# Two node stages of a GNN kernel: small steps of layer norm over four groups, a Relu on ScalarE in elu, an output bias on TensorE

### Which function is being tuned?

```python
edge_index = jnp.stack([src, dst])
x = _layernorm(x + L0(x, edge_index, ...), axis=-1)
x = _layernorm(x + L1(x, edge_index, edge_attr_2, ...), axis=-1)

def L0(x, ...):                       # message passing, mean over edges
    m = relu(concat([x[src], x[dst]]) @ W_msg + b_msg)
    agg = segment_sum(m, dst) / maximum(cnt, 1)
    h = concat([x, agg]) @ W_upd + b_upd
    h = where(h >= 0, h, prelu_a * h)
    return (h - mean) * rsqrt(var + BN_EPS) * gamma + beta     # batch norm over nodes

def L1(x, ...):                       # GATv2, 4 heads of 32
    h = elu(x @ w_in + b_in)
    x_l, x_r = h @ w_l + b_l, h @ w_r + b_r
    z = leaky_relu(x_l[src] + x_r[dst] + e_feat, 0.2)          # edges and self loops
    alpha = einsum(z, att)                                     # per head
    a = softmax of alpha over the edges of one dst
    agg = segment_sum(x_l[src] * a, dst)
    return elu(agg + bias_conv) @ w_out + b_out
```

### What does the change do?

In both stages layer norm's mean and variance are put together from the raw statistics of four groups at once: the aggregation (four instructions a group) and the thirteen small steps on 4 columns a group become eighteen steps on 16 columns for every four groups. For this the loads and stores get four buffers and the residual eight, and the lags behind layer norm grow. In elu, `max(x + b - 1, -1)` on VectorE becomes `Relu(x + b)` on ScalarE, and the missing -1 goes into the biases behind it (`bz`, `bc`, `bout`) once, in the first stage. In the last stage the output bias, added to x1 by GpSimd before, is added by a bf16 matmul of ones with three bf16 parts of the bias into the projection's PSUM. In the middle stage the projections to x_l and x_r become one matmul of 256 columns for each tile, with one function that copies both out. The order of the functions in every engine's list is new. Before the middle stage the semaphores of the stages before are cleared and freed, with a barrier of all engines.

```diff
+def run_ring(eng, stages, groups, ring=RING):
+
+    deepest = max(lag for _, lag in stages)
+    first, last = -(-deepest // ring) + 1, groups // ring
+
+    def step(i, u, least, most):
+        for stage, lag in stages:
+            if least <= lag <= most:
+                stage(i + (u - lag) // ring, (u - lag) % ring)
+    for g in range(ring * first):
+        step(g // ring, g % ring, 0, g)
+    with eng.Fori(first, last) as i:
+        for u in range(ring):
+            step(i, u, 0, deepest)
+    for g in range(ring * last, groups + deepest):
+        step(g // ring, g % ring, g - groups + 1, deepest)
+
...
-def norm_stages(nc, dve, gate, src, src_ready, stats, mv, tiny, stat_sb, mv_sb, step, used, done):
-
-
+def norm_batches(nc, dve, src, src_ready, stats, tiny, stat_sb, step, used, done, groups):
...
+    links = 18
+
+    def slots(u):
+        half = u // BATCH
+        return slice(half * BATCH * TILES, (half + 1) * BATCH * TILES)
...
-    def aggregate(i, u):
-        g = i * 2 + u
-        dve.wait_ge(stat_sb, g + 1)
-        need(dve, done, g - 1)
-        dve.sem_inc(gate, 1)
-        for k in range(TILES):
-            last = nc.vector.bn_aggr(mv[u][:, k, :], stats[:, k, :])
-        last.then_inc(mv_sb, 1)
-
     def link(n):
         def stage(i, u):
-            g = i * 2 + u
-            y, shift, t = (tiny[u][:, j, :] for j in range(3))
+            if u % BATCH == BATCH - 1:
+                small_step(n, i, u)
+            elif isinstance(i, int) and i * ROUND + u == groups - 1 and n == links - 1:
+                for m in range(links):
+                    small_step(m, i, u)
+
+        def small_step(n, i, u):
+            g, b = i * ROUND + u, i * 2 + u // BATCH
+            y, shift, total, t, diff, v = (tiny[:, j, slots(u)] for j in range(6))
+            mean_a, spread_a, mean_b, spread_b = (stats[:, slots(u), j] for j in (1, 2, 4, 5))
             if n == 0:
-                dve.wait_ge(mv_sb, g + 1)
-                need(dve, used, g - 1)
+                dve.wait_ge(stat_sb, g + 1)
+                need(dve, used, (b - 1) * BATCH)
+                nc.vector.tensor_tensor(diff, mean_a, mean_b, ALU.subtract).then_inc(step, 1)
+                return
+            if n > 2:
+                dve.wait_ge(step, b * links + n)
+            if n == 1:
+                ins = nc.vector.tensor_tensor(v, spread_a, spread_b, ALU.add)
+            elif n == 2:
+                ins = nc.vector.tensor_tensor(total, mean_a, mean_b, ALU.add)
+            elif n == 3:
+                ins = nc.vector.scalar_tensor_tensor(diff, diff, 0.25, diff, ALU.mult, ALU.mult)
+            elif n == 4:
+                ins = nc.vector.scalar_tensor_tensor(v, v, 1.0 / D, diff, ALU.mult, ALU.add)
+            elif n == links - 1:
+                nc.vector.scalar_tensor_tensor(shift, total, -0.5, y, ALU.mult, ALU.mult).then_inc(step, 1)
+                dve.wait_ge(step, (b + 1) * links)
+                dve.sem_inc(done, 1)
+                return
             else:
-                dve.wait_ge(step, g * (LN_LINKS - 1) + n)
-            steps = inv_sqrt_steps(nc, y, mv[u][:, :, 1], t)
-            if n < len(steps):
-                steps[n]().then_inc(step, 1)
-            else:
-                nc.vector.scalar_tensor_tensor(shift, mv[u][:, :, 0], -1.0, y, ALU.mult, ALU.mult).then_inc(done, 1)
+                ins = inv_sqrt_steps(nc, y, v, t)[n - 5]()
+            ins.then_inc(step, 1)
         return stage
-    return [stat(k) for k in range(TILES)], aggregate, [link(n) for n in range(LN_LINKS)]
+    return [stat(k) for k in range(TILES)], [link(n) for n in range(links)]
 
 
...
+        def release(kept=()):
+
+            nc.clear_and_free_semaphores([s for s in held if s not in kept])
+            held[:] = list(kept)
+            nc.all_engine_barrier()
...
                 dve.sem_inc(mean_sb, 1)
                 dve.wait_ge(mean_ps, 1)
                 nc.vector.tensor_scalar(emean[:, :], ps[0:2, 0:1], 1.0 / n_edges, None, ALU.mult).then_inc(mean_sb, 1)
+                dve.sem_inc(fold_sb, 1)
+                dve.wait_ge(fold_ps, 1)
+                chain(nc.vector.tensor_copy(fold[:, :], ps_f[:, 0:2]))
                 chain(nc.vector.tensor_tensor(bz, bl, br, ALU.add))
-                chain(nc.vector.tensor_scalar(binm1, bin_, -1.0, None, ALU.add))
+                chain(nc.vector.tensor_tensor(bz, bz, fold[:, 0:1], ALU.subtract))
+                chain(nc.vector.tensor_tensor(bz, bz, fold[:, 1:2], ALU.subtract))
                 chain(nc.vector.tensor_tensor(bc, bconv, bl, ALU.add))
-                chain(nc.vector.tensor_scalar(bcm1, bc, -1.0, None, ALU.add))
+                chain(nc.vector.tensor_tensor(bc, bc, fold[:, 0:1], ALU.subtract))
+                chain(nc.vector.tensor_tensor(bout[:, :], bout[:, :], ps_f[:, P:2 * P], ALU.subtract))
+                chain(nc.vector.memset(bo16[:, :, :], 0.0))
+                for part, row in enumerate((0, 32, 64)):
+                    chain(nc.vector.tensor_copy(bopart[:, :], bout[:, :]))
+                    chain(nc.vector.tensor_copy(bo16[row:row + 1, :, :], bopart[row:row + 1, :].unsqueeze(1).broadcast_to([1, TILES, D])))
+                    if part < 2:
+                        chain(nc.vector.tensor_tensor(bout[:, :], bout[:, :], bopart[:, :], ALU.subtract))
                 chain(nc.vector.tensor_tensor(wsum[:, :], wlr[:, 0, :], wlr[:, 1, :], ALU.add))
...
@@ -762,207 +838,194 @@
                 chain(nc.vector.tensor_tensor(bn_shift, bet, bn_shift, ALU.subtract))
 
 
...
-                run_stages(sp, [(load, 0), (store_x1, 4), (store_lr, 7)], GROUPS)
-                for u in range(2):
+                    sp.dma_start(group_rows(xl_t, g, ROW3), xl[v][:, :, :]).then_inc(st_l[v], 16)
+                run_ring(sp, [(load, 0), (store_x1, 11), (store_lr, 15)], GROUPS, ROUND)
...
             def _(pool):
                 def normalise(i, u):
-                    g = i * 2 + u
-                    need(pool, nrm, g + 1, gate)
-                    need(pool, st_x1[u], i * 16, gate)
-                    need(pool, x1t_ps, g - 1, gate)
-                    for k in range(TILES):
-                        last = nc.gpsimd.tensor_scalar(x1[u][:, k, :], r[u][:, k, :], tiny[u][:, 0, k:k + 1],
-                                                       tiny[u][:, 1, k:k + 1], ALU.mult, ALU.add)
+                    g, v, b = i * ROUND + u, u % RING, i * 2 + u // BATCH
+                    need(pool, nrm, b + 1, gate)
+                    need(pool, st_x1[v], b * 16, gate)
+                    need(pool, x1t_ps, g - RING + 1, gate)
+                    for k in range(TILES):
+                        col = u * TILES + k
+                        last = nc.gpsimd.tensor_scalar(x1[v][:, k, :], r[u][:, k, :], tiny[:, 0, col:col + 1], tiny[:, 1, col:col + 1],
+                                                       ALU.mult, ALU.add)
                     last.then_inc(x1_sb, 1)
-                run_stages(pool, [(normalise, 0)], GROUPS)
+                run_ring(pool, [(normalise, 0)], GROUPS, ROUND)
 
             @block.tensor
...
             def _(pe):
                 def turn_y(i, u):
-                    g = i * 2 + u
+                    g = i * ROUND + u
                     pe.wait_ge(yt, g + 1)
...
-                def left(i, u):
-                    g = i * 2 + u
+                    nc.tensor.matmul(ps_z[:, :], wsum[:, :], el[u % 2][:, :], start=True, stop=True).then_inc(z_ps, 1)
+
+                def left_right(i, u):
+                    g = i * ROUND + u
                     need(pe, l_sb, g)
-                    for k in range(TILES):
-                        last = nc.tensor.matmul(ps_l[:, k * D:(k + 1) * D], el[u][:, k * P:(k + 1) * P], wlr[:, 0, :],
+                    need(pe, r2_sb, g)
+                    for k in range(TILES):
+                        last = nc.tensor.matmul(ps_lr[:, k, :], el[u % 2][:, k * P:(k + 1) * P], wlr[:, :, :].rearrange("p j d -> p (j d)"),
                                                 start=True, stop=True)
-                    last.then_inc(l_ps, 1)
-
-                def right(i, u):
-                    g = i * 2 + u
-                    need(pe, r2_sb, g)
-                    for k in range(TILES):
-                        last = nc.tensor.matmul(ps_r[:, k * D:(k + 1) * D], el[u][:, k * P:(k + 1) * P], wlr[:, 1, :],
-                                                start=True, stop=True)
-                    last.then_inc(r_ps, 1)
+                    last.then_inc(lr_ps, 1)
 
...
-                run_stages(pe, [(turn_y, 1), (self_scores, 5), (scores, 6), (left, 5), (turn_x1, 3), (right, 5), (hidden, 3)], GROUPS)
+                run_ring(pe, [(turn_y, 0), (self_scores, 11), (hidden, 9), (scores, 12), (turn_x1, 8), (left_right, 11)], GROUPS, ROUND)
 
             @block.scalar
             def _(act):
                 def batch_norm(i, u):
-                    g = i * 2 + u
```

(185 more changed lines are left out.)

213 lines of the change are left out of this document (100 added, 113 removed).

### Where does the old version spend its time?

The page is one execution under the profiler, slowest core; times in us unless marked ns, Lnnn a source line. Parts: engine busy times, 40 slices in busy tenths (PEclk is TensorE's granted clock), DMA queues, the critical chain, the costliest instruction groups (busy, mean ns, idle before and its releaser), DMA issues. The chain is left out here.

```text
span 4273.5 us, 86878 instructions
## 1 busy us (share of the span) xinstructions
PE 3418.7 (80%) x17350; PEld 2603.2 (61%) x17350; DVE 2728.7 (64%) x9778; ACT 1223.9 (29%) x3039; POOL 2503.4 (59%) x3341
## 2 busy tenths in 40 slices
PE   0788889888887996999998988898888886666665
PEld 0566666666665664777776666666666654565655
DVE  1334334343333667888885676666667665999999
ACT  0111111111112444666662111111211111333333
POOL 0566666666664222333335777777777776666665
PEclk9877777787777998999996676766666776777777
DMA  9544444454444895666664444444444443444444
GB/s 257 169 137 146 136 144 138 141 146 137 139 143 127 293 290 186 217 216 221 216 207 134 116 117 113 116 112 113 115 116 117 112 114 93 163 159 160 160 159 132
DMA packets 557287, 665.11 MB, mean 156 GB/s; under 512 B 69555, under 2 KB 325008, under 8 KB 557234
## 3 DMA queue, kind: packets, MB, share of 16 engines
q1 hardware_dynamic: 445842, 527.34, 40.0%
q0 software_dynamic: 58016, 111.44, 9.5%
q10 hardware_dynamic: 53376, 25.77, 2.2%
HBM read 445.97 MB, written 237.84 MB: 160 GB/s over the span
## 5 line engine op out<-in xcount | busy, mean ns | idle before, releaser
L1051 POOL DMA_INDIRECT gl<-xl,gidxa x392 | 434.2, 1108 | 185.2 <-issue 101.2
L1064 POOL DMA_INDIRECT sums<-osuma,sidxa x392 | 427.9, 1092 | 195.6 <-issue 188.4
L514 POOL DMA_INDIRECT sums<-osum,sidx x392 | 392.7, 1002 | 248.1 <-issue 175.7
L499 POOL DMA_INDIRECT xe<-in_x,gidx x392 | 383.0, 977 | 173.2 <-issue 89.3
L825 POOL TENSOR_SCALAR x<-r,ty 128x128 f32<-128x128 f32 x392 | 229.2, 597 | 379.6 <-DVE ty L166 379.6
L645 DVE RECIPROCAL rcnt<-ps_a 128x1 f32<-128x1 f32 x392 | 65.5, 167 | 460.9 <-ACT carry L598 459.4
L1093 PE MATMUL psa_z<-picka,xwa 128*128 128x128 f32 x1568 | 353.7, 370 | 0.0
L1347 PE MATMUL ps_o<-wout,el 128*128 128x128 f32 x784 | 153.8, 357 | 229.9 <-DVE el L1410 229.9
L1093 PEld LDWEIGHTS psa_z<-picka,xwa 128*128 128x128 f32 x1568 | 320.1, 284 | 0.0
L1133 PE MATMUL psa_a<-pay,samea 128*128 128x132 f32 x784 | 238.2, 397 | 90.0 <-ACT osuma L1162 90.0
L542 PE MATMUL ps_x<-pick,xw 128*128 128x128 f32 x1568 | 301.7, 371 | 1.6 <-DVE pick L623 1.6
(11 more groups left out here) (196 smaller groups left out, 8792.6 us busy)
## 6 DMA issues: line engine op xcount, KB each, us to landing
xw<-in_x SPq DMA_DIRECT2D x392, 128.0 KB
xn<-in_x SPq DMA_DIRECT2D x196, 256.0 KB, 3.0
x<-x SPq DMA_DIRECT2D x196, 256.0 KB, 3.0
xwa<-xr SPq DMA_DIRECT2D x392, 128.0 KB
sums<-blank SPq DMA_DIRECT2D x98, 272.0 KB
sn<-sums SPq DMA_DIRECT2D x98, 272.0 KB, 2.7
xl<-xlo SPq DMA_DIRECT2D x98, 264.0 KB, 3.0
ln<-xl SPq DMA_DIRECT2D x98, 264.0 KB, 2.9
```

Of the source, the lines that this page charges most:

```text
L499: pool.indirect_dma_start(out=xe[u][:, k, :], out_offset=None, in_=x, in_offset=bass.IndirectOffsetOnAxis(ap=gidx[u][:, 0, k:k + 1], axis= ...
L514: pool.indirect_dma_start(out=sums0, out_offset=bass.IndirectOffsetOnAxis(ap=sidx[u][:, k:k + 1], axis=0), in_=osum[u][:, k, :], in_offset ...
L1051: pool.indirect_dma_start(out=gl[u][:, k, :], out_offset=None, in_=xl_t, in_offset=bass.IndirectOffsetOnAxis(ap=gidx[u][:, 0, k:k + 1], ax ...
L1064: pool.indirect_dma_start(out=sums1, out_offset=bass.IndirectOffsetOnAxis(ap=sidx[u][:, k:k + 1], axis=0), in_=osum[u][:, k, :], in_offset ...
```

### What were the times without the change?

| what | value |
|---|---|
| time, median of 3 runs | 4277.52 us (4267.19 to 4293.67) |
| span of the profiled execution | 4273.5 us |
| busy over the span | PE 80%, DVE 64%, POOL 59%, ACT 29% |
| middle node stage, stretch 1900 to 2200 us | busy of 300 us: PE 285.0, DVE 257.8, ACT 193.6, POOL 117.9; granted clock 1.00 |
| last node stage, stretch 3600 to 4000 us | busy of 400 us: PE 254.4, DVE 385.0, ACT 141.2, POOL 279.8; granted clock 0.78 |

### What happened to the run time?

New time over old: 1.010, so slower.

With the change the kernel takes 4322.55 us, median of 4 runs (4315.21 to 4325.47), against 4280.87 us for the kernel before (4267.19 to 4293.67). The ratio is 1.010, with a 95% interval of 1.0076 to 1.0124: one per cent slower.

The account below looks back on a forecast made before the run. The prediction took TensorE's wait on ScalarE to pace the middle stage and the residual's buffer loop the last one. From 4277 us, +130 middle, -105 last and +10 small terms gave 4312 us, range 4240 to 4400.

Parts of the forecast that it names:

- +130 forecast: Middle node stage: +110 us from TensorE's new wait of about 1.9 us a step, perhaps +20 from a dropping clock.
- the cheaper steps at the ends: Middle node stage: some 80 us of cheaper steps at both ends, beside about 87 full steps.
- the rival forecast: TensorE keeps full clock, last stage falls to VectorE's 4.7 us: -190 against +110, 4200 us; faster by over 1%: 0.14.

### Why was the prediction right, and where its terms were off?

The forecast was 4312 us, slower by some 0.7%, as the sum of a loss in the middle node stage, a nearly equal gain in the last one, and 10 us at the start. Measured were 4322.55 us, 1.0% above the kernel before.

**The main cause of the outcome: a new wait in the middle stage.** The changed lists put turn_y at the head of TensorE's step and give it the same lag as batch_norm (before, it came one step later), which heads ScalarE's step. (turn_y is TensorE's transpose of batch norm's result.) ScalarE ends its step with the two copies of left_right's result, and left_right, the projection to x_l and x_r, ends TensorE's. So TensorE's last work of a step and its first of the next are tied through three ScalarE operations, and it waits 1.87 us in a step of 7.26 us; before, a step took 6.03 us on the mean. The forecast had this loop. The stage grew from 614 to 762 us, +148 us, while the whole span grew by 40. With turn_y moved behind turn_x1 and nothing else changed, the stage took 563 us and the kernel 4110.63 us against 4266.21 us for the kernel before on the same chip: a ratio of 0.963 where the change as made has 1.010. That one place in a list is worth 4.7% of the time of before.

**It is not ScalarE's load.** The change gives ScalarE a Relu of 0.68 us a group. With the Relu cut to 4 columns the kernel took 1.0085 times the time of before, inside the interval of the change itself (1.0076 to 1.0124), and the step stayed 7.26 us: ScalarE just waited longer for left_right. The Trainium skill, "Perfetto Trace Analysis", section "Optimization Strategies", advises for a matmul engine that idles to "optimize those engines that are blocking the critical path"; here ScalarE is the engine that TensorE waits for, and taking the Relu from it gave nothing, because the Relu lay beside the path that TensorE waits for.

**The size of the loss.** The step was put at 5.5 + 1.9 = 7.4 us; it is 7.26. The drop of TensorE's clock was put at "perhaps" 20 us, from no row; 15 of the 85 full steps, from one batch norm's start to the next, took 8.9 to 10.8 us, in sum 36 us more than at 7.26 us each. In those steps the granted clock was 0.68 to 0.81, in the other 70 it was 1.00. The clock's term is thus 16 us short of what was measured, and the whole sum 18: +130 forecast, +148 measured. The step's 0.14 us, 12 us over 85 steps, came back in the cheaper steps at the ends, which took about as much longer than forecast (an estimate: 107 us beside the 85 full steps' 655, where the forecast leaves 95).

The merged projection was put at nothing, because it moves as many columns as the two before. That term was wrong, by a little: for a group the two took 1.14 + 1.06 us, the merged one takes 1.89, so TensorE's own work fell by 0.3 us a group. In the kernel before:

```profile
1907.71 1.14 PE L864 MATMUL ps_l<-wlr,el 128*128 128x128 f32 x8
...
1909.42 1.06 PE L872 MATMUL ps_r<-wlr,el 128*128 128x128 f32 x8
```

**The last stage: the right sum from a loop that is only part of it.** Forecast was a loop of 5.5 us, in which the residual waits for a buffer that normalise (layer norm's last step, on ScalarE) frees; the stage was to lose 115 us by it and give 10 back in a longer drain, and it lost 104. The loop is there: the residual waits for normalise, and with the join of GpSimd's two products cut to one of them the steps took 4.9 to 5.2 us with that wait in each. So the loop is 5.0 us, not 5.5. The mean step is 5.57 us because in every second step the join comes too late and the exponential waits for it: that join starts only when GpSimd's last product is there, behind some 3 us in which TensorE stood still, and takes 2.5 to 3.8 us, partly or wholly at half clock, where the join of the short step between takes 1.95 to 2.2 us at full clock. What a faster GpSimd would change there was not tested. The forecast weighed neither the join nor its clock in this stage. The drain did not grow: from the last exponential to the end it was 20.2 us before and 19.9 after. That the stage's sum came out right is therefore luck: a loop put half a microsecond too long stood in for a wait that was left out. With the join halved the kernel took 0.9966 times the time of before, and with normalise as one operation 0.9957 (that run's clock rose as well); each took some 61 us off the stage.

**What VectorE gave.** Its busy time fell from 513 to 315 us in the middle stage and from 646 to 369 us in the last one. The last stage was its own, 96% busy, and became shorter. Its work there was put at 4.7 us a group as the floor of the rival forecast; its busy time is 3.8 us a group (369 us over 98), and with normalise as one operation single steps took 4.3 us. The middle stage was TensorE's, and gained only once TensorE no longer waited: 614 us before, 563 with turn_y moved. Of these 51 us some 30 are the merged projection (an estimate, 0.3 us over 98 groups), not VectorE's; the rest was not separated. The small steps show why batching pays: in the middle stage one took 0.15 to 0.17 us on 4 columns before (medians by line), and takes 0.16 to 0.18 us on 16 columns. The Trainium skill, "Perfetto Trace Analysis", section "Optimizing Scalar/DVE Operations", says that each instruction carries an overhead, and that grouping into larger operations can help if the engine is saturated. These times agree with the first half. The second fits, but is not shown by itself: the last stage, where VectorE was 96% busy, gained, and the middle stage, where it was busy 86% and TensorE 95% of a stretch, was not limited by it. How much of the last stage's gain comes from the batched steps, from the Relu and from the bias on TensorE was not separated.

**The small terms.** The bias folding and the clearing of semaphores were put at 10 us; the middle stage begins 2.4 us later than before.

### To carry to other kernels

In software pipelining over several engines, follow each engine's list past its end into its next step: two entries of the same lag at the heads of two lists, and another dependent pair at their tails, close a loop through both engines even though every single wait looks short. A trace shows it as an engine that idles once a step, always ahead of its first entry, and moving that entry back in the list is one line to try. Before making an engine's work smaller, find out whether its work lies on such a loop.

### What did the runs show of the hardware?

TensorE's clock is uneven inside a stage. In the middle stage after, where TensorE stood still about 1.9 us in each step of 7.26 us, the granted clock was 0.93 on the mean, between 0.90 and 0.98 in stretches of 100 us. It was 1.00 in 70 of the 85 full steps; the other 15 ran partly or wholly at the lower of the two levels (1.2 GHz), though TensorE's wait ahead of turn_y was 1.95 to 2.03 us in them and 1.87 to 2.03 us in the others. On the timeline the hidden layer's matmul of 1.02 us then takes 1.91 us:

```profile
2060.17 1.91 PE L928 MATMUL ps_h<-x1T,win 128*128 128x512 f32 x2
...
2068.33 1.02 PE L928 MATMUL ps_h<-x1T,win 128*128 128x512 f32 x2
```

With turn_y moved, where TensorE hardly waits, the clock was 0.98 over the stage and 1.00 in every stretch of 100 us from 1700 us on, and once the pipeline was full no step was above 5.7 us. In the last stage the granted clock was 0.80 after the change and 0.89 when normalise became one operation, with the same matmuls on TensorE; why it rose was not tested.
